# Attention stage: queries and keys turned in blocks and laid out through DRAM, half a batch's scores moved beside the next batch's maxima

## What was changed

The lists get a fifth stretch of attention: score, pv, copy and norm of quads 2 and 3 (and turn1 1) of a batch now stand in the next segment, among the next batch's maxima, and a sixth list (T_ORDER) holds the last batch's second half alone. Projection is done with the weights as the stationary side, so that queries and keys come out turned (128 columns of weights by 512 rows of x, columns ordered by pair half); a block of evens and one of odds make the rotation. The three bf16 parts go to DRAM (`put`, four a batch) and come back as six slots of 16 partitions each for QT and for KTt (`get`, two a batch, six DMAs each). The transposes and moves called `stack` go away. The causal mask is added once a bank in place of once a head. The normalisations `xn`, `mscale` and `xn2` go from VectorE to ScalarE, with the shift from GpSimd.

```diff
-P_USERS = {"turn": "AD", "qk": "D", "v": "A", "stack": "A"}
+P_USERS = {"turn": "AD", "blk": "D", "v": "A"}
+def second_half(item):
+    return item[0] in ("score", "pv", "copy", "norm") and item[1] >= QUAD // 2 or item == ("turn1", 1)
...
 def segments():
-    for items in [P_ORDER, AP_ORDER] + [ORDER] * (B - 2) + [AM_ORDER]:
-        seg = Segment(items, start)
+    for items in [P_ORDER, AP_ORDER] + [ORDER] * (B - 2) + [AM_ORDER, T_ORDER]:
+        seg = past = Segment(items, start, past)
...
# run: which batch an item is of
-                a = n - 1 if n > 0 else None
+                    a = n - 2 if second_half(item) else n - 1 if n > 0 else None
...
# sync
+                elif kind == "put":
+                    sp.wait_ge(low_ready, p * 4 + c + 1)
+                    if p >= 2:
+                        sp.wait_ge(qk_in[c // 2], 16 * SLOTS * (p - 1))
+                    sp.dma_start(t["qk"][p % 2, c // 2, :, c % 2].rearrange("m p n -> p m n"), parts[:, c % 2]
+                                 ).then_inc(put_in[c % 2], 16)
+                elif kind == "get":
+                    for i in range(2):
+                        sp.wait_ge(put_in[i], 16 * (2 * p + c + 1))
+                    if p >= 2:
+                        sp.wait_ge(a_ready, seg.at("a", ("score", QUAD - 1, len(SCU) - 1)))
+                    for s, part in enumerate(SLOTS_OF[c]):
+                        sp.dma_start((KTt if c else QT)[s * DH:(s + 1) * DH, p % 2].rearrange("p h n -> p (h n)"),
+                                     t["qk"][p % 2, c, part].rearrange("b (i h) n -> (b i) (h n)", h=H)
+                                     ).then_inc(qk_in[c], 16)
...
# scalar
+                if kind == "xn":
+                    nc.scalar.activation(xn[:, s % 2, :], x_all[:, row, :], ACT.Identity, bias=shift[:, row:row + 1],
+                                         scale=rs[:, row:row + 1]).then_inc(xn_ready, 1)
+                elif kind == "mid":
+                    nc.scalar.copy(parts[:, c % 2, 1], rest[:, c % 2]).then_inc(mid_ready, 1)
-                    for h, where in ((0, Q_HI), (H, K_HI)):
-                        src = r[:, h:h + H, :].unsqueeze(2).to_broadcast([P, H, 3, DH])
-                        nc.scalar.copy(sk[:, h:h + H, where, :], src).then_inc(high_ready, 1)
+                    nc.scalar.copy(parts[:, c % 2, 0], rot[:, c % 2]).then_inc(high_ready, 1)
...
# vector
+                    nc.vector.tensor_tensor(rot[:, c % 2], ps, rope[:, 0], ALU.mult)
+                    nc.vector.tensor_tensor(rest[:, 1 - c % 2], ps, rope[:, 1], ALU.mult).then_inc(p_dve, 1)
...
# tensor
-                elif kind == "stack":
-                    for h in range(OCT):
-                        ins = nc.tensor.transpose(p16[0:SR, r, h * P:(h + 1) * P], stack[:, s % 2, c * OCT + h, :],
-                                                  ident16[:])
+                elif kind == "blk":
+                    cols = slice(c * P, (c + 1) * P)
+                    for k in range(KT):
+                        ins = products(nc, p_ps[:, r, :], (wqkv_hi[:, k, cols], wqkv_lo[:, k, cols]),
+                                       (xT_hi[:, k, :], xT_lo[:, k, :]), k == 0, k == KT - 1)
...
# max
+                        for i in range(2):
+                            pe.wait_ge(qk_in[i], 16 * SLOTS * (a + 1))
...
-                        ins = nc.tensor.matmul(a_ps[:, r, n // hb, o + w - P:o + w], ident16[:], causal[:],
+                    for n in range(nh // hb):
+                        diagonal = a_ps[:, r, n, 0:hb * w].rearrange("p (h n) -> p h n", h=hb)[:, :, w - P:w]
+                        ins = nc.tensor.matmul(diagonal, ident16[:], causal[:].unsqueeze(1).to_broadcast([P, hb, P]),
                                                start=False, stop=True, skip_group_check=True)
```

More of the change, by code:

```diff
@@ L66 @@
 A_USERS = {"max": "D", "mturn": "A", "score": "A", "norm": "D", "turn1": "AD"}
-P_USERS = {"turn": "AD", "qk": "D", "v": "A", "stack": "A"}
+P_USERS = {"turn": "AD", "blk": "D", "v": "A"}
 M_USERS = {"wo": "A", "turn2": "AD", "logit": "A", "lturn": "D"}
-P_KINDS = {"xn", "turn", "qk", "v", "rot", "high", "split", "stack"}
-M_KINDS = {"wo", "stat", "add", "xn2", "turn2", "logit", "lturn"}
+P_KINDS = {"xn", "turn", "blk", "v", "rot", "high", "split", "mid", "put", "get"}
+M_KINDS = {"wo", "stat", "mscale", "add", "xn2", "turn2", "logit", "lturn"}
+def second_half(item):
+    return item[0] in ("score", "pv", "copy", "norm") and item[1] >= QUAD // 2 or item == ("turn1", 1)
 def users_of(item):
-    if item[0] == "stack" and item[2] == 3:
-        return "D"
     return A_USERS.get(item[0]) or M_USERS.get(item[0]) or P_USERS.get(item[0], "")
@@ L91 @@
[L91 to L100, removed]
@@ L101 @@
-    ("score", 3, 5), ("stack", 2, 3), ("copy", 2), ("pv", 3, 1), ("turn1", 0), ("stack", 3, 0), ("pv", 3, 2),
-    ("pv", 3, 3), ("norm", 2), ("copy", 3), ("stack", 3, 1), ("norm", 3), ("stack", 3, 2), ("stack", 3, 3),
-    ("lturn",), ("turn1", 1),
+    ("xn", 0), ("max", 0, 0), ("xn", 1), ("score", 2, 0), ("turn", 0), ("score", 2, 1), ("max", 0, 1), ("max", 0, 2),
+    ("score", 2, 2), ("pv", 2, 0), ("score", 2, 3), ("max", 0, 3), ("turn", 1), ("score", 2, 4), ("max", 0, 4),
+    ("max", 0, 5), ("xn", 2), ("xn", 3), ("max", 0, 6), ("pv", 2, 1), ("max", 0, 7), ("turn", 2), ("score", 2, 5),
@@ L109 @@
[L109 to L123, removed]
+    ("xn", 0), ("xn", 1), ("xn", 2), ("rot", 0), ("turn", 0), ("rot", 1), ("xn", 3), ("turn", 1), ("turn", 2),
@@ L124 @@
+    ("pv", 1, 3), ("mturn", 1), ("norm", 1), ("v", 3), ("turn1", 0),
 ]
 P_ORDER = [
[L126 to L129, removed]
@@ L130 @@
-    ("stack", 1, 3), ("high", 3), ("stack", 2, 0), ("split", 3), ("stack", 2, 1), ("stack", 2, 2), ("v", 3),
-    ("stack", 2, 3), ("stack", 3, 0), ("stack", 3, 1), ("stack", 3, 2), ("stack", 3, 3),
+    ("xn", 0), ("xn", 1), ("put", 0), ("xn", 2), ("turn", 0), ("rot", 0), ("xn", 3), ("turn", 1), ("turn", 2),
+    ("turn", 3), ("blk", 0), ("put", 1), ("rot", 1), ("high", 0), ("high", 1), ("mid", 0), ("blk", 1), ("mid", 1),
+    ("split", 0), ("split", 1), ("blk", 2), ("blk", 3), ("rot", 2), ("put", 2), ("put", 3), ("v", 0), ("split", 2),
@@ new lines @@
+    ("score", 0, 4), ("max", 1, 6), ("max", 1, 7), ("mscale",), ("max", 1, 8), ("pv", 0, 1), ("pv", 0, 2),
+    ("score", 0, 5), ("score", 1, 0), ("score", 1, 1), ("pv", 0, 3), ("add",), ("score", 1, 2), ("max", 1, 9),
+    ("score", 1, 3), ("pv", 1, 0), ("score", 1, 4), ("copy", 0), ("max", 1, 10), ("msplit", 1), ("score", 1, 5),
+    ("pv", 1, 1), ("norm", 0), ("pv", 1, 2), ("xn2",), ("mturn", 1), ("turn2",), ("copy", 1), ("pv", 1, 3),
+    ("norm", 1), ("logit",), ("turn1", 0), ("lturn",),
+]
@@ L146, with __init__ @@
+T_ORDER = [
+    ("score", 2, 0), ("score", 2, 1), ("score", 2, 2), ("score", 2, 3), ("pv", 2, 0), ("score", 2, 4),
+    ("score", 2, 5), ("pv", 2, 1), ("score", 3, 0), ("score", 3, 1), ("pv", 2, 2), ("pv", 2, 3), ("score", 3, 2),
+    ("copy", 2), ("score", 3, 3), ("pv", 3, 0), ("score", 3, 4), ("score", 3, 5), ("pv", 3, 1), ("pv", 3, 2),
+    ("copy", 3), ("pv", 3, 3), ("norm", 2), ("norm", 3), ("turn1", 1),
 ]
 class Segment:
-    def __init__(self, items, start):
-        self.items, self.start = items, start
+    def __init__(self, items, start, past):
+        self.items, self.start, self.past = items, start, past
@@ L184, in segments @@
     start, out = FREE, []
-    for items in [P_ORDER, AP_ORDER] + [ORDER] * (B - 2) + [AM_ORDER]:
-        seg = Segment(items, start)
-        assert seg.total["a"] % A_RING == 0 and seg.total["p"] % P_RING == 0
+    past = None
+    for items in [P_ORDER, AP_ORDER] + [ORDER] * (B - 2) + [AM_ORDER, T_ORDER]:
+        seg = past = Segment(items, start, past)
         start = seg.after()
@@ L223, in attention_block @@
         xn = sb("xn", [P, 2, D])
-        xT_hi = sb("xT_hi", [P, 2, KT, P], F32R)
-        xT_lo = sb("xT_lo", [P, 2, KT, P], F32R)
-        rot = sb("rot", [P, 2, 2 * D])
-        rest = sb("rest", [P, 2, 2 * D])
-        stack = sb("stack", [P, 2, 2 * H, SR], BF16)
+        xT_hi = sb("xT_hi", [P, KT, S], F32R)
+        xT_lo = sb("xT_lo", [P, KT, S], F32R)
+        rot = sb("rot", [P, 2, S])
+        rest = sb("rest", [P, 2, S])
+        parts = sb("parts", [P, 2, 3, S], BF16)
         nmax = sb("nmax", [P, TB, H])
@@ L238, in attention_block @@
         rs = sb("rs", [P, NT])
+        neg = sb("neg", [P, NT])
+        shift = sb("shift", [P, NT])
+        mneg = sb("mneg", [P, TB])
         mix = sb("mix", [P, TB, D])
@@ L281, in attention_block @@
         low_ready = sem("low_ready")
+        put_in = [sem(f"put_in{i}") for i in range(2)]
+        qk_in = [sem(f"qk_in{i}") for i in range(2)]
         nparts_step = sem("nparts_step")
@@ L406, in emit @@
                 if kind == "rot":
-                    s = item[1]
-                    pool.wait_ge(p_dve, seg.at("pD", ("qk", s)))
```

(162 more changed lines are left out.)

170 lines of the change are left out of this document (78 added, 92 removed).

## The program it belongs to

```python
# B, S, D = 4, 512, 256; 16 heads of 16; E = 16 experts, top 4, inner size 176; shared expert 704
q, k, v = (proj(W) for W in (Wq, Wk, Wv))                  # of layernorm(x), no scale or shift
q, k = rope(q), rope(k)                                    # pairs (2i, 2i+1) of a head turn together
scores = where(causal, q @ k.T / sqrt(16), -max)
x = x + layernorm((softmax(scores) @ v) @ Wo.T)
x = x + layernorm(moe(layernorm(x)))                       # routed experts plus one shared expert
```

## Where the time went without the edit

| | before |
|---|---|
| time, median of 3 runs | 676.41 us (675.94 to 678.43) |
| profiled execution: its own time, its span | 677.88 us, 676.1 us |
| PE / DVE / ACT / POOL busy share of the span | 81% / 68% / 56% / 50% |
| mean granted TensorE clock | 0.933 |
| first maxima product starts | 62.12 us |
| last weighted sum of values (L821) starts | 333.8 us |
| the four copies of values (L487), one a batch | first starts at 70.0 us, last at 276.4 us |
| PE busy in 80 to 320 us (eight stretches of 30 us) | 211.5 of 240 us |
| PE busy from 380 us on | 240.1 of 296 us |

### Profiler output for the unedited kernel

How to read it: one execution, slowest core, us unless ns; L and a number is a source line. 1 busy time by engine, 2 the same in 40 slices (tenths; PEclk the granted TensorE clock), 3 DMA queues, 4 the chain that set the end, 5 groups by cost and what they waited for, 6 DMA issues and landing times. The chain is left out here.

```text
span 676.1 us, 12750 instructions
## 1 busy us (share of the span) xinstructions
PE 548.1 (81%) x4116; PEld 420.4 (62%) x4116; DVE 457.8 (68%) x1110; ACT 375.5 (56%) x713; POOL 334.7 (50%) x342
## 2 busy tenths in 40 slices
PE   0466999888889988888988999895999999999500
PEld 0355555564556554553477888784998999999400
DVE  2786994599838994676389576462898666665257
ACT  1155289548770779308674533542887666666304
POOL 2447055115430345005343677772666887777613
PEclk9978799999997999889999999996999999999855
DMA  8996000000000000000040363447799888887593
GB/s 288 312 312 236 1 3 2 1 3 1 2 1 1 3 1 3 1 1 3 1 130 1 109 224 135 154 154 226 197 245 212 141 148 144 133 134 114 67 367 125
DMA packets 57582, 73.36 MB, mean 109 GB/s; under 512 B 5104, under 2 KB 50864, under 8 KB 57520
## 3 DMA queue, kind: packets, MB, share of 16 engines
q1 hardware_dynamic: 40960, 51.15, 24.3%
q0 software_dynamic: 14448, 19.31, 16.4%
q10 hardware_dynamic: 2112, 2.10, 0.9%
HBM read 33.22 MB, written 39.12 MB: 107 GB/s over the span
## 5 line engine op out<-in xcount | busy, mean ns | idle before, releaser
L1219 POOL DMA_INDIRECT acc_dram<-yout,xin x79 | 123.9, 1568 | 54.0 <-ACT yout L1347 20.3
L634 DVE TENSOR_REDUCE nmax<-a_ps 128x2 f32<-128x768 f32 (+3 forms) x88 | 95.6, 1121 | 15.1 <-PE a_ps L782 14.4
L443 POOL TENSOR_SCALAR_AFFINE_SELECT probs<-probs 128x256 f32<-128x256 f32 (+1 forms) x96 | 48.6, 516 | 94.8 <-ACT probs L509 94.7
L509 ACT ACTIVATE probs<-a_ps 128x1024 f32<-128x1024 f32 (+1 forms) x96 | 81.3, 886 | 13.9 <-PE a_ps L804 12.6
L780 PE MATMUL a_ps<-KTt,QT 96*128 96x128 bf16 (+3 forms) x256 | 68.4, 339 | 19.2 <-DVE nmax L634 11.0
L1207 POOL DMA_INDIRECT xs_dram<-xrow,idx x64 | 67.1, 1048 | 29.6 <-issue 18.0
L1861 PE MATMUL gate_ps<-w_all,rxT_hi 128*128 x316 | 79.1, 333 | 2.7 <-DVE rxT_lo L1673 1.6
L410 POOL TENSOR_TENSOR rot<-rot,rest 128x512 f32<-128x512 f32 x16 | 21.9, 1370 | 85.4 <-DVE rest L606 85.4
L1667 DVE TENSOR_TENSOR h<-rsilu,gate_ps 128x176 f32<-128x176 f32 x79 | 26.6, 337 | 49.2 <-ACT rsilu L1326 48.8
L780 PEld LDWEIGHTS a_ps<-KTt,QT 96*128 96x128 bf16 x256 | 26.6, 104 | 50.4 <-DVE nmax L634 27.9
L1884 PE MATMUL y_ps<-w_all,hT_hi 128*128 x237 | 57.2, 310 | 0.8 <-DVE hT_lo L1678 0.8
(11 more groups left out here) (265 smaller groups left out, 1488.1 us busy)
## 6 DMA issues: line engine op xcount, KB each, us to landing
xs_dram<-zeros SPq DMA_DIRECT2D x1, 10783.5 KB, 37.5
xin<-xs_dram SPq DMA_DIRECT2D x79, 136.5 KB, 2.7
w_all<-in_wex_dram SPq DMA_DIRECT2D x16, 480.0 KB, 4.1
acc_dram<-zeros SPq DMA_DIRECT2D x2, 2176.0 KB, 16.0
x_all<-in_x_dram SPq DMA_DIRECT2D x4, 512.0 KB, 6.8
acc_dram<-yst SPq DMA_DIRECT2D x4, 512.0 KB, 3.0
raw<-in_wex_dram SPq DMA_DIRECT2D x16, 128.0 KB, 5.1
total<-acc_dram SPq DMA_DIRECT2D x4, 512.0 KB, 10.1
```

The source lines that it names most:

```text
L443: pool.affine_select(out=pr, in_=pr, pattern=[[0, nh], [1, P]], compare_op=ALU.is_ge, fill=0.0, base=0, channel_multiplier=-1).then_inc(ma ...
L509: nc.scalar.activation(dst, src, ACT.Exp, scale=float(DH) ** -0.5).then_inc(a_act, 1)
L634: nc.vector.tensor_reduce(nmax[:, i, h:h + nh].rearrange("p (b h) -> p b h", h=hb), src, AX.X, ALU.max, negate=True).then_inc(a_dve, 1)
L1219: pool.indirect_dma_start(out=acc[a][:, :], out_offset=bass.IndirectOffsetOnAxis(ap=xin[:, p % XIN, XROW - 1:XROW].bitcast(mybir.dt.uint32 ...
```

## On the chip

The edit cost 7.0% of the run time.

The changed kernel takes 725.61 us (median of 10 runs, 716.64 to 728.93) where the kernel before takes 676.04 us (10 runs): the ratio is 1.070, 95% interval 1.066 to 1.074. It is slower by 50 us; 33 us less were forecast. The profiled execution of the changed kernel took 721.65 us, 4 us under the median, so its stretches add up to 44 us more, not 50.

A forecast was written before the change was run, and what follows sets the result against it. TensorE was taken to bound attention, busy 211.5 of 240 us. Sum: 676 - 50 (attention) + 11 (late start) + 6 (later waits, lone last half) = 643 us, 80% range 624 to 662.

The forecast's parts named there:

- a shorter attention stage: Attention, 272 us from first maxima to last weighted sums, was to fall to 222 us, 50 us less.
- the sign: Whole kernel: forecast faster at 0.90, within 0.5% at 0.03, slower at 0.07.
- -50 us for the rest: Attention stage: TensorE work from 239 to 200 us, at a 90% busy share 222 us in place of 272.
- +17 for start and waits: Way through DRAM: 11 us for the late first maxima, 6 us for later waits and the lone last half.
- The 12 gets of a batch: Copies back from DRAM: 12 of 256 KB, 3.1 MB, take 10 us at 306 GB/s, plus two latencies.
- The puts wait for the fill: Start: first puts wait till about 61 us; first maxima at about 75 us, 13 us late, taken as 11 us.
- Later gets: Later attention segments: gets have some 15 us of slack; 6 us allowed for waits and the lone last half.
- Transposes and masks: TensorE in attention: 31 us of stack transposes and 8.5 us of mask products (80 at 106 ns) go.
- this price: Stack transposes priced at their TensorE busy time: 41.6 us for four batches, 31 us of it inside attention.
- Levelling: Attention: maxima and scores load different engines, so side by side they level them; TensorE reaches a 90% busy share.
- The strongest way to slower: Gets of 16 partitions at half rate: maxima wait 13 us three times, 20 us at start, 685 us; slower 0.07.
- The expert stage stays: Expert stage, outside attention: no change in time.

## Review

### Why the prediction was wrong

The forecast was 643 us from 676, by a shorter attention stage less a late start; measured were 725.6 us.

**The main cause: the copies back from DRAM land in only 16 partitions at a time, and run at about 130 GB/s.** With the three parts spread to six slots in DRAM, so that one copy fills 96 partitions, the rate was 233 to 251 GB/s and the kernel took 687.8 us, 38 us less; cutting the runs from 16 KB to 1 KB, with twice the number of copies, did not raise the rate (121 to 126 GB/s) or shorten the time (725.6 us). No run separates whether reading some parts more than once in DRAM had a share in the low rate. The six slots of a layout, 1.57 MB, take 14 to 15 us from the first issue to the last landing, a wide copy of the same bytes about 9.5; TensorE waits 10.4, 9.5 and 9.7 us for layouts or for the maximum rows queued behind them, and 19.4 us before the first maxima, and its clock falls to 0.5 meanwhile, which is the 1.2 GHz level. The Trainium skill, "SBUF — State Buffer", section "Door 1: The DMA port swizzle", says that partitions 0 to 15 reach only 4 of 16 ports, with 104 GB/s measured for 1 MiB; the trace is near it but a quarter above, with 130 to 132 GB/s for queued copies to groups of 16 partitions.

**The second cause: the first puts wait for the zero fill, and preparation waits for the puts.** The puts of the first two blocks were ready at 33 us. SyncE stood still for 31 us at an issue behind the 10.8 MB fill and issued them at 52 us, and the first landed only at 64.9 us, when the last bytes of the fill had moved; the two part buffers stop preparation meanwhile. With wide copies and the fill moved to idle stretches of the queue the kernel took 657.9 us, 30 us less than with wide copies alone, and the first maxima came at 63.4 us in place of 89.8. No run separates the stop of SyncE from the wait behind the fill's bytes. The trace speaks for the second: the fill kept all DMA engines busy from 20 us until 64.9 us, at 303 to 383 GB/s, so a put issued at 33 us behind it could hardly have landed sooner.

The measured parts, taken in that order, are: the rest of the change -18.3 us (657.92 against 676.22), the fill ahead of the puts +29.8 (687.75 - 657.92), the narrow copies +37.9 (725.61 - 687.75). Their sum, 49.4 us, is the measured difference by construction; narrow copies with the fill moved weren't run, so what each is worth in the other order is open. The narrow copies aren't all of the sign: with wide copies and the fill left at the start the kernel still took 687.8 us against 675.5. The forecast had -50 us for the rest, where -18.3 was measured, and +17 for start and waits, where +67.7 was measured.

Point by point:

- *The 12 gets of a batch, 3.1 MB, take 10 us at 306 GB/s.* This step failed by the most. The rate was read from a stretch in which only the zero fill moves, out of all 128 partitions; the gets ran at 130 to 132 GB/s, and the first batch's took 28 us from the first issue (71.2 us) to the first maxima (99.3 us). Even as wide copies, in the same direction, the two layouts took 16 us.
- *The puts wait for the fill till 61 us; first maxima at about 75 us, 11 us net.* The wait was named and nearly right, with the first put landing at 64.9 us; its effects were not named. Preparation stopped for it and went on at half clock, so that the gets were issued from 71.2 us on, and then took 28 us. First maxima came at 99.3 us, 37 us late, not 13. That an engine stands still behind the fill could be read from the trace of the kernel before, where one issue took 29.89 us.
- *Later gets have some 15 us of slack; 6 us for waits.* Failed by size: a put stands behind the first get and landed 13.3 us after its issue, and the second get waits for that put and takes 14 to 15 us itself, which ate the slack; three waits of 9.5 to 10.4 us.
- *Transposes and masks take 39.5 us off TensorE, the share rises to 90%, 50 us less.* Direction right, size wrong. With both faults mended, TensorE's busy time between first maxima and the first down product fell by 27 us (253.4 to 226.0) and the stretch by 21 (287.9 to 267.1): the share fell from 88% to 85%. Leaving 256 of the 512 transposes and their moves out of the kernel before (batches 2 and 3 then work on the queries and keys of 0 and 1) brought 4.1 us, interval 2.1 to 6.8, where this price, 20.8 us of busy time at an 88% share, gives 24. TensorE's busy time fell by 15.7 us, but most of that came back as waiting. The group's busy time was no measure of what its removal frees. Levelling did not show.
- *The strongest way to slower: narrow gets at half the rate, 13 us for each later segment and 20 us at the start, 685 us.* It named the main cause, with waits of about 10 us for 13, but the start was too small (20 us for 37), and it stood upon a gain of 50 us where 18 were measured, so it gave 685 us for 725.6. Slower had a chance of 0.07.
- *The expert stage stays.* Held: 326.1, 325.3 and 325.9 us.

What stays open is what sets the 64.5 us of a segment once the copies no longer gate it. The waits of weight loads point to the two score units that VectorE and ScalarE must free. A third unit wasn't tried; attention holds eight PSUM banks (four for scores, two for preparation, two for the weighted sums). What ScalarE's normalisations or the mask alone are worth wasn't run either.

### What to carry to other kernels

Price a DMA by the partitions that it lands in, from a row of a transfer of the same shape; a rate read from a 128-partition transfer is not that of a 16-partition one. A transfer that comes to stand on the path inherits everything that its queue and its issuing engine do ahead of it, large background fills above all: put those where the queue is idle, behind the last urgent transfer of a stage. Time removed from TensorE is worth its busy time only where TensorE waits for nobody; if weight loads already wait for units to be freed, check first by leaving the work out.

### What the runs showed of the hardware

- Issuing is not always cheap. Behind a 10.8 MB fill in rows of 1,092 bytes, itself issued in 0.4 us, the next issue took 29.89 us on SyncE in the kernel before, 30.85 us in the changed one, and 30.92 us on ScalarE, with the fill moved there. With that move alone the changed kernel took 733.9 us in place of 725.6, as ScalarE began normalising at 52 us. The Trainium skill, "DMA: Bandwidth & Descriptors", section "Issuing engines are not separate DMA queues", says that issuing from several engines saves only the time that the sequencer takes to start a DMA, usually small beside the DMA itself; here that time was 31 us, so the choice of the engine mattered by its cost to that engine. Issued as two halves of 5.5 and 5.3 MB, the fill held nothing up, but the next issue came 30 and 27 us behind them, so whether a half would have stopped it wasn't tried.
- Copies to 16 partitions in 1 KB runs cost more to issue (7.6 to 9.8 us for the twelve of a layout, against 2.6 to 2.8 for six in 16 KB runs) and moved no faster.
- With 253.4 us of products in 287.9 us, a busy share of 88% on TensorE, taking out 128 transposes a batch, for two batches, still shortened the kernel by only 4.1 us (2.1 to 6.8).
